# Two adds per tile move from GpSimd to accumulating DMAs, and three VectorE operations stand later

**Trace summary.** How to read it: one execution, slowest core, us unless ns; L and a number is a source line. 1 busy time by engine, 2 the same in 40 slices (tenths; PEclk the granted TensorE clock), 3 DMA queues, 4 the chain that set the end, 5 groups by cost and what they waited for, 6 DMA issues and landing times.

```text
span 653.7 us, 13225 instructions
## 1 busy us (share of the span) xinstructions
PE 640.2 (98%) x2641; PEld 485.2 (74%) x2641; DVE 556.1 (85%) x1400; ACT 542.6 (83%) x1893; POOL 380.1 (58%) x341
## 2 busy tenths in 40 slices
PE   6889999999999999999999999999999999999998
PEld 6567777777777777777777777777777777786673
DVE  1687998989889889898998988989889889898982
ACT  4178898998989989899898898998989989898851
POOL 6765575666655666656767565666655656333530
PEclk9889999999999999999999999999999999999999
DMA  6172033021130221303202123032130220201100
GB/s 228 23 209 91 12 93 100 13 92 42 61 98 12 91 71 34 97 11 91 88 18 96 28 74 99 12 91 52 51 98 11 91 87 18 95 4 63 71 1 0
DMA packets 29801, 42.75 MB, mean 65 GB/s; under 512 B 16772, under 2 KB 25468, under 8 KB 27313
## 3 DMA queue, kind: packets, MB, share of 16 engines
q1 hardware_dynamic: 24019, 41.18, 19.7%
q0 software_dynamic: 5632, 1.35, 2.4%
q10 hardware_dynamic: 130, 0.00, 0.0%
HBM read 39.23 MB, written 1.91 MB: 63 GB/s over the span
## 4 chain that ended last, share of the span: by engine, by line
PE 90%; DVE 3%; ACT 2%; DMA 2%; issue 2%; POOL 1%; SPq 0%; DVEq 0%; ACTq 0%
PE y_ps L775 21%; PE y_ps L776 21%; PE y_ps L777 21%; PE x_ps L761 14%; PE s_ps L785 5%; ACT prod L506 1%; PE y_ps L864 1%; POOL gathered L446 1%; DMA x_shifted<-x_scratch 1%; PE y_ps L866 1%; PE y_ps L865 1%; PE y_ps L882 1%; DVE acc_v L643 1%; PE y_ps L810 1%; PE y_ps L871 1%
## 5 line engine op out<-in xcount | busy, mean ns | idle before, releaser
L506 ACT ACTIVATE prod<-y_ps,x_rows 128x128 f32<-128x128 f32 x1216 | 339.2, 397 | 44.5 <-PE y_ps L777 37.4
L775 PE MATMUL y_ps<-w_hi,x_hi 128*128 128x512 f32 (+1 forms) x640 | 308.8, 483 | 1.8 <-ACT x_hi L479 1.2
L421 POOL TENSOR_TENSOR acc_g<-acc_g,prod 128x512 f32<-128x512 f32 x128 | 172.9, 1351 | 175.5 <-ACT prod L506 174.2
L776 PE MATMUL y_ps<-w_lo,x_hi 128*128 128x512 f32 (+1 forms) x640 | 249.9, 390 | 0.0
L777 PE MATMUL y_ps<-w_hi,x_lo 128*128 128x512 f32 (+1 forms) x640 | 249.3, 390 | 0.0
L636 DVE SCALAR_TENSOR_TENSOR acc_v<-y_ps,x_rows,acc_v 128x128 f32<-128x128 f32 x768 | 215.4, 342 | 5.2 <-PE y_ps L777 2.8
L411 POOL DMA_INDIRECT gathered<-in_table,rows_now x168 | 179.5, 1068 | 54.1 <-issue 31.7
L643 DVE TENSOR_TENSOR acc_v<-acc_v,prod 128x512 f32<-128x512 f32 (+1 forms) x192 | 135.6, 706 | 53.8 <-ACT prod L506 53.2
L775 PEld LDWEIGHTS y_ps<-w_hi,x_hi 128*128 128x128 f32 x640 | 120.6, 188 | 45.8 <-ACT x_hi L479 1.8
L776 PEld LDWEIGHTS y_ps<-w_lo,x_hi 128*128 128x128 f32 x640 | 121.0, 189 | 40.6 <-issue 0.3
L777 PEld LDWEIGHTS y_ps<-w_hi,x_lo 128*128 128x128 f32 x640 | 120.4, 188 | 25.7
(11 more groups left out here) (80 smaller groups left out, 285.6 us busy)
## 6 DMA issues: line engine op xcount, KB each, us to landing
x_shifted<-x_scratch SPq DMA_DIRECT2D x20, 1228.5 KB
x_rep<-x_scratch SPq DMA_DIRECT2D x21, 175.5 KB
x_diag<-x_rows SPq DMA_DIRECT2D x176, 7.5 KB
gathered<-in_table,rows_now POOLq DMA_INDIRECT x168
S<-in_w SPq DMA_DIRECT2D x6, 416.0 KB, 7.7
w_raw<-in_w SPq DMA_DIRECT2D x1, 1344.0 KB, 7.2
x_scratch<-gathered SPq DMA_DIRECT2D x21, 58.5 KB
wt_sb<-in_wt SPq DMA_DIRECT2D x1, 768.0 KB
```

The costliest lines, as they stand in the source:

```text
L421: nc.gpsimd.tensor_tensor(acc_g[:, tp, 0:width], acc_g[:, tp, 0:width], prod[:, SLOT[c], 0:width], ALU.add).then_inc(g_op, 1)
L506: last = nc.scalar.activation(into[:, i * CROSS:(i + 1) * CROSS], y_bank(c)[:, i * CROSS:(i + 1) * CROSS], ACT.Copy, scale=x0_rows[:, par, ...
L775: mm(y, hi, w1_hi[:, w], start=True, stop=False)
L776: mm(y, hi, w1_lo[:, w], start=False, stop=False)
```

**Timings so far.**

| | before |
|---|---|
| time, median of 3 runs | 655.81 us (653.01 to 657.57) |
| profiled execution: time / span | 655.51 us / 653.7 us |
| TensorE busy | 640.2 us, 98% of the span |
| VectorE busy | 556.1 us, 85% |
| ScalarE busy | 542.6 us, 83% |
| GpSimd busy | 380.1 us, 58% |
| of it, the adds (128 of 1351 ns) | 172.9 us |
| of it, the gathers (168 of 1068 ns) | 179.5 us |

**Task.**

```python
x0 = xk = e                              # (512, 39, 16)
for W in (f0, f1, f2):                   # 128 outputs each
    z = einsum('bfd,bgd->bfgd', x0, xk).reshape(b, f * g, d)
    xk = einsum('bpd,pm->bmd', z, W)
    outs.append(xk)
z = sum(concatenate(outs, axis=1), axis=-1)
h = relu(concatenate([z, dense_ctx], axis=1) @ W_top1 + b_top1)
y = relu(h @ W_top2 + b_top2) @ W_top3
```

**Patch.** GpSimd's two adds of a tile become DMAs that GpSimd issues and that add the product onto `acc_g` in memory. Each waits for the DMA before it. The last tile keeps the adds. The merge, until now at the end of its own tile, stands at the next tile's fourth chunk (index 3), the fold at the fifth instead of the third, x2 at the sixth instead of the fourth.

```diff
-AT_FOLD, AT_X2 = 2, 3
+AT_MERGE, AT_FOLD, AT_X2 = 3, 4, 5
...
+        def adds_to(n, c):
+
+            return n * (G_OPS * 16) + G_OPS_TO[c] * 16
...
                 gp.wait_ge(prod_ready, n * PRODUCTS + PRODUCTS_TO[c])
-                wait(gp, g_op, n * G_OPS + G_OPS_TO[c] - 1)
-                nc.gpsimd.tensor_tensor(acc_g[:, tp, 0:width], acc_g[:, tp, 0:width],
-                                        prod[:, SLOT[c], 0:width], ALU.add).then_inc(g_op, 1)
+                gp.sem_inc(waits_over, 1)
+                last = isinstance(n, int) and n == TILES - 1
+                wait(gp, g_op, n * (G_OPS * 16) if last else adds_to(n, c) - 16)
+                gp.sem_inc(waits_over, 1)
+                if last:
+                    wait(gp, g_last, G_OPS_TO[c] - 1)
+                    nc.gpsimd.tensor_tensor(acc_g[:, tp, 0:width], acc_g[:, tp, 0:width],
+                                            prod[:, SLOT[c], 0:width], ALU.add).then_inc(g_last, 1)
+                else:
+                    nc.gpsimd.dma_start(acc_g[:, tp, 0:width], prod[:, SLOT[c], 0:width],
+                                        accum_op=ALU.add).then_inc(g_op, 16)
...
-                        wait(act, g_op, (n - 1) * G_OPS + G_OPS_TO[c])
+                        wait(act, g_op, adds_to(n - 1, c))
...
                 dve.wait_ge(v_op, (n + 1) * V_OPS)
-                dve.wait_ge(g_op, (n + 1) * G_OPS)
+                if isinstance(n, int) and n == TILES - 1:
+                    dve.wait_ge(g_last, G_OPS)
+                else:
+                    dve.wait_ge(g_op, (n + 1) * (G_OPS * 16))
...
+                        if c == AT_MERGE and (t or not isinstance(s, int) or s):
+                            merge(n - 1, before)
                         if c == AT_FOLD and (t or not isinstance(s, int) or s):
                             fold(n - 1, before)
...
-                    merge(n, (par * GROUPS + t) % 2)
...
+            merge(TILES - 1, (TILES - 1) % 2)
             fold(TILES - 1, (TILES - 1) % 2)
```

More of the change, by code:

```diff
@@ L222, in program @@
         diag_loaded = [sem("diag_loaded0"), sem("diag_loaded1")]
-        g_op = sem("g_op")
+        g_op, g_last = sem("g_op"), sem("g_last")
         ones_set = sem("ones_set")
```

**After the run.** Change in run time: +27.1%.

The changed kernel takes 832.84 us (median, 825.24 to 837.01), the kernel before 654.6 us on the same chip: a ratio of 1.271 (1.264 to 1.278), 178 us slower.

What follows compares the result with a forecast made beforehand. The prediction took TensorE to bound the main stage, so removing adds saves nothing. A late x2 adds 25 to 63 us over 63 tiles, likeliest 36, with slow DMAs on top: 692 us, range 664 to 738.

Steps and rivals of the forecast that it cites:

- TensorE sets the pace, so removing GpSimd's adds gains nothing: Main stage, 200 to 260 us: TensorE busy all 60.00, GpSimd 38.29; the change leaves the time or makes TensorE wait.
- x2 comes 0.4 to 1.0 us too late per tile, 25 to 63 us in all, because merge and fold stand later: x2, loaded by TensorE after its ninth chunk: 1.0 us late, up to half taken back; 36 us likeliest over 63 tiles.
- At about 4 us each a tile's two DMAs are just in time for the merge; at 5 us each it slips by 1 to 2 us: Ahead of each merge: second product 5.2 us earlier, second DMA waits for the first; any slip per tile comes on top.
- likeliest case: Whole kernel: late x2 costs 36 us over 63 tiles, giving 692 us; slow DMAs would come on top.
- The other side named: VectorE gains 1.09 us, x2 in time in nearly all tiles: about 656 us; chance of within 1% was 0.17.

**Why the prediction was wrong.**

**What set the result.** Most of the loss of 178 us, some 112 to 125, comes from one meeting per step. Each step loads 1228.5 KB of `x_shifted`, input of the first layer, in rows of 10.5 KB. In the step shown, the accumulating DMA issued 0.44 us behind it lands after 9.6 us instead of 3.4, the merge waits 4.59 us for it, and TensorE stands idle for 4.98 us and then runs some 6 us at a granted clock of 0.50. A step takes 35.99 us instead of 26.69. With almost none of that load the changed kernel took 708.16 us instead of 832.84, and with the whole load in seven pieces of 1.5 KB per row 721.26 us, while the kernel before, with almost none of it, took 651.98. With the accumulating DMAs alone, and merge, fold and x2 at their old places, the kernel took 805.89 us. Of the rest of the loss 29 us are the late x2; some 25 stay open.

**TensorE sets the pace, so removing GpSimd's adds gains nothing.** This held. TensorE was busy throughout the main stage before, and VectorE's busy time fell from 556.1 to 538.7 us without any gain. The prediction overlooked that the later positions need the adds gone: with the later positions and the adds kept, the kernel took 814.29 us, because VectorE's fold, x2 and first-layer products then stand behind GpSimd's adds (a fold of 1.40 us instead of 0.42).

**x2 comes 0.4 to 1.0 us too late per tile, 25 to 63 us in all, because merge and fold stand later.** The mechanism was right and the size near the lower end. (Taking back half of 1.0 us leaves 0.5 us, or 32 us in all, and not 0.4 and 25.) With the load small, TensorE waited 0.29 and 0.71 us for x2 in two of a step's tiles and not at all in the third, 25.7 us over the run, and fold and x2 moved right behind the merge brought 708.16 down to 679.17 us: 29 us.

**At about 4 us each a tile's two DMAs are just in time for the merge; at 5 us each it slips by 1 to 2 us.** This is the step that failed. It gave all accumulating DMAs one duration, and the likeliest case took them to be in time. In two tiles of three they land in about 3.4 us and the merge finds them there; in the third, where the second one is issued behind the load, it is 9.6 us in the step shown and 8.4 to 11.3 in the others. That term was worth about 112 to 125 us, by the runs with the load in pieces and with a small load, where the prediction had put nothing into its likeliest case. The page before lists the load with its size and count (1228.5 KB, 20 times), and windows of the kernel before, for two tiles in succession, show it: the DMA share, the last figure but one of a row, is 0.09 in one and 0.44 in the next.

```profile
309.40:318.85 9.45, 9.45 (x40) 7.28 (x39) 9.29 (x22) 8.00 (x29) 5.57 (x5) 1.00 0.09 18
318.85:328.14 9.29, 9.29 (x39) 7.12 (x39) 9.13 (x23) 7.91 (x30) 7.42 (x7) 1.00 0.44 157
```

The prediction didn't ask what else is on the DMA engines when the new transfers run.

**TensorE's clock.** The prediction counted a wait of TensorE at its length. In the step shown, 5.74 us of waits came with 3.56 us of slower work, most of it at the granted clock of 0.50 (1.2 GHz) behind the 4.98 us of idle time.

**The other side named** (ScalarE's product comes earlier, VectorE runs ahead by the whole merge and fold, and x2 is in time) did not come: the adds ahead of the merge still waited for ScalarE's product, 0.82 us in a quiet tile and 1.48 in the tile with the load.

**What to carry to other kernels.**

Before work moves from an engine to DMAs with a deadline, look up which big transfers run in the same stretch and which is issued first, and give the DMA its duration beside them, not alone. A large background load on the same DMA engines is better issued behind the transfer with the deadline, or in pieces: here that transfer landed in 4.2 us ahead of the load, in 4.9 us behind the first of seven pieces, and in 9.6 us behind the whole load. What it does to the kernel's time was measured for the pieces only: 721.26 us instead of 832.84. Where two engines' instructions overlap without harm, as GpSimd's adds did with VectorE's multiply-adds from PSUM, moving one of them in time can cost more than the work itself.

**What the hardware showed.**

Issued 0.44 us behind a load of 1228.5 KB in rows of 10.5 KB, a 256 KB accumulating DMA with 2 KB rows on another queue landed after 9.6 us; issued 1.21 us ahead of the same load after 4.2; issued 0.45 us behind the first of seven pieces of it in rows of 1.5 KB after 4.9; with no such load 3.4 in the median. The Trainium skill, DMA: Bandwidth & Descriptors, section Queues, rings and completion order, says that a DMA engine takes turns between the queues it has work for and drains a whole packet of one before it switches. The landings of 9.6 and 4.9 us would fit that, but no run here shows it, because the pieces were also issued over a longer time, most of them behind the DMA.

VectorE's instructions with only SBUF operands ended behind a GpSimd add that had begun before them: a fold took 1.40 us instead of 0.42, an x2 1.04 instead of 0.28, while multiply-adds that read PSUM kept their 1.11. The Trainium skill, SBUF — State Buffer, section SBUF: two separate sides, says that VectorE with two SBUF inputs and GpSimd share a pair of ports that one instruction holds to its end. The trace agrees: at 397.75 the fold began 0.26 us into an add of 1.38 and ended 0.28 us behind it.

TensorE's granted clock was 0.50 behind an idle time of 4.98 us and back at 1.00 some 6 us later. With the later positions and the adds kept, two windows from 411.4 to 417.0 us, behind a wait of 2.56 us, have 0.71 and 0.68. In the run with the small load, with waits of 0.29 and 0.71 us, it was 1.00 from 200 to 600 us.
